# A ring of 18 x tiles, a ring of 4 masks, new instruction orders, and small prefix sums on VectorE

## What was changed

The x tiles lie in one ring of 18 tiles of 128 x 1024, in place of 4 batches of 4; a load waits for the store of the tile 18 loads earlier. Masks and their comparisons go through 4 slots in place of 8. weight_prefix and weight_columns run on VectorE, which reads the weight seeds from PSUM itself; ScalarE's copy of them (weight_seeds_out) is gone. All x tiles of batch 0 are loaded ahead of adj, and the statistics and half of the normalisation of batch 0 are done before or among the preparation of the weights. Every engine has a new order of steps.

```diff
-    XS = 4
-    MB = NT
+    XT = 18
+    MB = 4
-        x_sb = sb("x_sb", [P, XS, CT, N], f32)
+        x_sb = sb("x_sb", [P, XT, N], f32)
...
-                if b >= XS:
-                    sp.wait_ge(x_stored[o], 16 * (b - XS + 1))
+                if b * CT + o >= XT:
+                    old_b, old_o = divmod(b * CT + o - XT, CT)
+                    sp.wait_ge(x_stored[old_o], 16 * (old_b + 1))
...
 GpSimd, each period
-                if is_batch(k + 1):
-                    for i in range(0, 2):
-                        scatter(k + 1, i)
-                if is_batch(k):
-                    for i in range(0, 8):
-                        gather(k, i)
-                if is_batch(k + 1):
-                    for i in range(2, 8):
-                        scatter(k + 1, i)
                 if is_batch(k + 3):
                     inverse_root(k + 3)
+                if is_batch(k + 2):
+                    for i in range(0, 2):
+                        scatter(k + 2, i)
                 if is_batch(k + 1):
-                    weight_prefix(k + 1)
-                    weight_columns(k + 1)
+                    for i in range(0, 5):
+                        gather(k + 1, i)
+                if is_batch(k + 2):
+                    for i in range(2, 8):
+                        scatter(k + 2, i)
+                if is_batch(k + 1):
+                    for i in range(5, 8):
+                        gather(k + 1, i)
...
 VectorE
+            def weight_prefix(b):
...
+                nc.vector.tensor_copy(wsum[0][:, :, PAD:], w).then_inc(s_ws, 1)
...
+                nc.vector.tensor_tensor(wsums[:, :, :], wsum[2][:, :, PAD:], wsum[2][:, :, 0:NT], ALU.add)\
+                  .then_inc(s_ws, 1)
+            def weight_columns(b):
+                dve.wait_ge(s_ws, 4 * b + 4)
+                dve.wait_ge(s_D, b + 1)
+                if b >= 1:
+                    dve.wait_ge(s_row0, 16 * b)
+                nc.vector.tensor_copy(row0[:, 0:1], psT[0:1, 0, 1:2])
+                nc.vector.tensor_tensor(tb[:, :, 0], wsums[:, 1, :], psT[:, 0, 0:1].broadcast_to([P, NT]), ALU.add)
+                nc.vector.tensor_tensor(tb[:, :, RW], wsums[:, 0, :], psT[:, 0, 1:2].broadcast_to([P, NT]), ALU.add)\
+                  .then_inc(s_df, 1)
...
+            for o in range(CT):
+                layer_stats(0, o)
+            mean_and_var(0)
             weights_prep()
...
 VectorE, the end of each new period
+                if is_batch(k - 1):
+                    combined(k - 1, 3)
+                    denominators(k - 1, 1)
+                if is_batch(k):
+                    sum_before(k, 0)
+                if is_batch(k - 1):
+                    for i in range(4, 6):
+                        combined(k - 1, i)
+                if is_batch(k):
+                    sum_before(k, 1)
+                    sum_after(k, 0)
+                    sum_before(k, 2)
+                    weight_prefix(k)
+                    sum_after(k, 1)
+                    weight_columns(k)
+                    sum_before(k, 3)
+                    sum_after(k, 2)
+                if is_batch(k - 1):
+                    combined(k - 1, 6)
+                if is_batch(k):
+                    sum_before(k, 4)
+                    sum_after(k, 3)
...
 TensorE, each new period
+                if is_batch(k - 1):
+                    weight_seeds(k - 1)
+                    seeded += 1
+                if is_batch(k):
+                    y_tile(k, 5)
+                if is_batch(k - 2):
+                    back(k - 2, 0)
+                    turned += 1
                 if is_batch(k):
                     for t in range(6, 8):
                         y_tile(k, t)
...
+                    for t in range(0, 8):
                         seeds(k, t)
                 if is_batch(k + 1):
+                    for t in range(0, 5):
                         y_tile(k + 1, t)
```

More of the change, by code:

```diff
@@ L138, in preln_graph_attention_kernel @@
         iota_i = prep[:, at + 48 + RW:at + 48 + RW + P].bitcast(i32)
+        at += 48 + RW + P
+        ones, minus_ones = prep[:, at:at + P], prep[:, at + P:at + 2 * P]
         psY = ctx.enter_context(nc.psum_tensor("psY", [P, 2, 2, 512], f32))
@@ L205, in is_batch, with x_slot, x_uses @@
             return 0 <= b < NB
[L207 removed]
+        def x_slot(b, o):
+            return (b * CT + o) % XT
+        def x_uses(b, o):
+            return (b * CT + o) // XT + 1
+        PERIODS = range(-3, NB + 5)
         def before_done(b, j):
@@ L255, in load_sorted @@
                   .then_inc(s_rel[i], 16)
[L257 to L267, removed]
+            for o in range(CT):
+                load_x(0, o)
+            for o in range(OT):
+                load_adj(o)
+            for n in range(CT, XT):
+                load_x(n // CT, n % CT)
             sp.wait_ge(s_const, 1)
@@ L271, in _, with next_x @@
             sp.wait_ge(s_zero, 32)
+            def next_x(b, o):
+                if b * CT + o >= XT:
+                    load_x(b, o)
             for k in PERIODS:
-                if is_batch(k):
[L275 to L279, removed]
-                if is_batch(k):
[L281 to L295, removed]
-                if is_batch(k + 1):
-                    for i in range(0, 4):
-                        load_sorted(k + 1, i)
+                if is_batch(k - 3):
+                    for i in range(0, 4):
+                        load_sorted(k - 3, i)
+                if is_batch(k - 5):
+                    for i in range(2, 4):
+                        store(k - 5, i)
+                if is_batch(k):
+                    next_x(k, 0)
+                if is_batch(k - 3):
+                    for i in range(0, 2):
+                        write_table(k - 3, i)
+                    write_row0(k - 3)
+                    write_table(k - 3, 2)
+                if is_batch(k - 4):
+                    store(k - 4, 0)
+                if is_batch(k - 3):
+                    write_table(k - 3, 3)
+                if is_batch(k):
+                    next_x(k, 1)
+                if is_batch(k - 4):
+                    store(k - 4, 1)
+                if is_batch(k):
+                    for i in range(2, 4):
+                        next_x(k, i)
             for o in range(OT):
@@ L523, in relu, with later_normalize, later_h_hi @@
                                      scale=out_scale[:, o:o + 1]).then_inc(s_relu, 1)
+            def later_normalize(b, o):
+                if b > 0 or o >= 2:
+                    normalize(b, o)
+            def later_h_hi(b, o):
+                if b > 0 or o >= 2:
+                    h_hi(b, o)
+            for o in range(2):
+                normalize(0, o)
+                h_hi(0, o)
             w_hi()
@@ L540, in _ @@
[L540 to L545, removed]
-                if is_batch(k + 2):
-                    y_row(k + 2, 1)
-                if is_batch(k + 1):
-                    masks(k + 1, 4)
-                    sign(k + 1, 2)
+                if is_batch(k - 1):
+                    q_row(k - 1, 1)
+                if is_batch(k - 3):
+                    for t in range(2, 4):
+                        relu(k - 3, t)
@@ new lines, in _ @@
+                if is_batch(k):
+                    later_h_hi(k, 0)
+                if is_batch(k - 3):
+                    relu(k - 3, 4)
+                if is_batch(k - 1):
+                    weights(k - 1)
+                if is_batch(k - 3):
+                    relu(k - 3, 5)
+                if is_batch(k):
+                    later_h_hi(k, 1)
+                if is_batch(k - 1):
+                    sign(k - 1, 0)
+                if is_batch(k - 3):
+                    relu(k - 3, 6)
@@ new lines, in _ @@
+                if is_batch(k - 1):
+                    for t in range(0, 2):
+                        masks(k - 1, t)
+                if is_batch(k):
+                    later_h_hi(k, 2)
+                if is_batch(k - 3):
+                    relu(k - 3, 7)
+                if is_batch(k - 1):
+                    for t in range(2, 4):
+                        masks(k - 1, t)
+                if is_batch(k - 2):
+                    r_exp(k - 2)
+                if is_batch(k):
+                    later_normalize(k, 1)
@@ new lines, in _ @@
+                if is_batch(k - 1):
+                    for t in range(4, 6):
+                        masks(k - 1, t)
+                if is_batch(k):
+                    later_h_hi(k, 3)
+                if is_batch(k - 1):
+                    masks(k - 1, 6)
+                if is_batch(k):
+                    later_normalize(k, 2)
+                if is_batch(k - 1):
+                    masks(k - 1, 7)
+                if is_batch(k):
+                    later_normalize(k, 3)
+                if is_batch(k - 2):
+                    second_scaled(k - 2, 0)
@@ new lines, in _ @@
+                if is_batch(k - 1):
+                    sign(k - 1, 1)
```

(194 more changed lines are left out.)

236 lines of the change are left out of this document (31 added, 205 removed).

## What the kernel has to compute

```python
h = jnp.maximum(_layernorm(x, axis=-1), 0.0)          # x: (32, 512, 1024) f32, over the last axis
q = jnp.einsum('c,bcn->bn', wq, h)
k = jnp.einsum('c,bcn->bn', wk, h)
scores = q[:, None, :] + k[:, :, None]
scores = jnp.where(scores > 0, scores, 0.01 * scores)
att = jax.nn.softmax(scores, axis=-1)
agg = jnp.einsum('bcn,bmn->bcm', h, att)
out = jnp.einsum('oc,bcm->bom', adj, agg) + bm[None, :, None]     # adj: (512, 512)
return x + jax.nn.relu(out)
```

## Where the time went without the edit

| what | value |
|---|---|
| median of 3 runs | 1859.79 us (1852.95 to 1860.08) |
| the profiled execution's own time | 1865.32 us |
| its span in the profile | 1863.4 us |
| PE (TensorE) busy | 1488.0 us, 80% |
| DVE (VectorE) busy | 1469.8 us, 79% |
| ACT (ScalarE) busy | 1342.9 us, 72% |
| POOL (GpSimd) busy | 803.5 us, 43% |
| chain that ended last | DMA 38%, POOL 23%, issue 17%, DVE 8%, PE 8%, ACT 3% |
| mean granted TensorE clock | 0.868 |

### Its profile

One profiled execution on the slowest core, in us unless ns is written; L12 is line 12 of the kernel. 1 busy time (PEld: TensorE's weight loads), 2 busy tenths in 40 slices (PEclk: granted clock), 3 DMA queues, 4 the chain that ended last, 5 costly groups with the idle time before them and its releaser, 6 DMA issues.

```text
span 1863.4 us, 27536 instructions
## 1 busy us (share of the span) xinstructions
PE 1488.0 (80%) x8592; PEld 1035.0 (56%) x8592; DVE 1469.8 (79%) x2747; ACT 1342.9 (72%) x2341; POOL 803.5 (43%) x1015
## 2 busy tenths in 40 slices
PE   1888788888888878879888878887788888778953
PEld 1655565565566555556555556655556655556622
DVE  4578788788888789878788878887988788877773
ACT  2568777677777768877777777776877677777753
POOL 1244444453445444445445434544444444433441
PEclk9988899788899888889888889988889988889975
DMA  5067788887887988877988778897778798877776
GB/s 214 30 237 262 302 299 326 318 309 285 308 304 294 340 315 300 304 293 286 342 319 319 284 292 308 300 358 303 274 298 307 273 361 310 295 274 290 268 299 262
DMA packets 150117, 543.48 MB, mean 292 GB/s; under 512 B 18098, under 2 KB 18098, under 8 KB 133588
## 3 DMA queue, kind: packets, MB, share of 16 engines
q1 hardware_dynamic: 90756, 338.27, 48.2%
q0 software_dynamic: 57344, 202.93, 29.6%
q10 hardware_dynamic: 1872, 0.53, 0.2%
HBM read 271.59 MB, written 270.08 MB: 291 GB/s over the span
## 4 chain that ended last, share of the span: by engine, by line
DMA 38%; POOL 23%; issue 17%; DVE 8%; PE 8%; ACT 3%; SPq 3%; POOLq 0%; ACTq 0%; DVEq 0%
DMA ysort<-yst,rank 12%; POOL gat L399 12%; DMA tab<-tb 12%; DMA tb<-ysort 9%; POOL ysort L388 6%; DMA out_dram<-x_sb 4%; PE psY L900 4%; DVE x_sb L712 3%; DVE tb L739 2%; DVE tb L728 2%; POOL wsum L361 2%; SPq L254 1%; PE psC L918 1%; ACT psT L522 1%; PE psT L940 1%
## 5 line engine op out<-in xcount | busy, mean ns | idle before, releaser
L900 PE MATMUL psY<-w_sb,h_sb 128*128 128x257 f16 x6144 | 711.6, 275 | 18.4 <-DVE h_sb L639 18.4
L900 PEld LDWEIGHTS psY<-w_sb,h_sb 128*128 128x128 f16 x6144 | 602.5, 98 | 176.0 <-issue 88.1
L918 PE MATMUL psC<-yst,mask 128*128 128x512 f32 x1024 | 527.6, 660 | 39.4 <-ACT mask L503 39.3
L388 POOL DMA_INDIRECT ysort<-yst,rank x256 | 270.9, 1058 | 373.4 <-DVE rank L678 295.3
L940 PE MATMUL psT<-ident,gat 128*128 128x128 f32 x1024 | 225.4, 374 | 198.3 <-DVE x_sb L712 173.6
L399 POOL DMA_INDIRECT gat<-tab,ri x256 | 289.7, 1132 | 167.8 <-issue 143.6
L918 PEld LDWEIGHTS psC<-yst,mask 128*128 128x128 f32 x1024 | 208.5, 216 | 271.7 <-issue 216.8
L661 DVE SCALAR_TENSOR_TENSOR junk_d<-qrow,yst,tie 128x1024 int8<-128x1024 f32 x256 | 316.5, 1282 | 0.0
L480 ACT ACTIVATE junk_a<-qrow,kcol,qk_scale 128x1024 int8<-128x1024 f32 x256 | 314.5, 1231 | 0.0
L940 PEld LDWEIGHTS psT<-ident,gat 128*128 128x128 f32 x1024 | 163.9, 193 | 251.7 <-issue 225.2
L508 ACT ACTIVATE gat<-gat,bco 128x512 f32<-128x512 f32 x256 | 172.7, 712 | 164.0 <-DVE bco L698 164.0
(11 more groups left out here) (87 smaller groups left out, 1050.0 us busy)
## 6 DMA issues: line engine op xcount, KB each, us to landing
tab<-tb SPq DMA_DIRECT2D x128, 1032.0 KB, 7.3
tb<-ysort SPq DMA_DIRECT2D x128, 516.0 KB, 5.9
x_sb<-in_x_dram SPq DMA_DIRECT2D x128, 512.0 KB, 6.9
out_dram<-x_sb SPq DMA_DIRECT2D x128, 512.0 KB, 8.3
ysort<-yst,rank POOLq DMA_INDIRECT x256, 8.7
gat<-tab,ri POOLq DMA_INDIRECT x256, 8.6
gat<-in_adj_dram SPq DMA_DIRECT2D x4, 256.0 KB, 8.7
tab<-row SPq DMA_DIRECT2D x32, 2.0 KB
```

The costliest lines, as they stand in the source:

```text
L388: nc.gpsimd.indirect_dma_start(ysort, bass.IndirectOffsetOnAxis(ap=rank[:, t:t + 1], axis=0), yst[:, t, :], None).then_inc(s_scat[t], 16)
L900: step = nc.tensor.matmul(psY[:, t % 2, j, 0:WB], h_sb[:, hp, c, t * P:(t + 1) * P], w_sb[:, wp, c, j * WB:(j + 1) * WB], start=(c == 0 an ...
L918: step = nc.tensor.matmul(psC[:, i, :], mask[:, t % MB, i, :], yst[:, t, 1:O + 1], start=(t == 0), stop=(t == NT - 1))
```

## Measured

Run time went up by 4.0%.

The changed kernel takes 1931.24 us (1927.03 to 1941.51, 4 runs) against 1859.93 us: a ratio of 1.040 with a 95% interval of 1.035 to 1.045, so it is slower by 4%.

A forecast was written before the change was run, and what follows sets the result against it. The prediction took one loop per batch through GpSimd, DMA queues and VectorE as the bound; 31 turns at minus 0.3 us and 8 us from the prologue made 1860 into about 1842 us, between 1775 and 1905.

The forecast's parts named there:

- The loop through GpSimd and VectorE: Once per batch, table write to prefix sums, 53.9 us; 4 to 5 us shorter before the scatters, overall even or a microsecond shorter.
- The sums: VectorE's prefix sums, joined by four combined rows (2.7 us) and small operations (1.5 to 2 us): 12.0 us becomes about 16.5.
- TensorE's second loop: Weight seeds wait for small sums, then three y tiles (2.8 us each), transposes, q's spread; ends within a microsecond of the sums.
- The other side: VectorE waits for TensorE's weight seeds and late gathers, 1.5 us a turn, giving about 1890 us; chance of slower 0.36.
- Moving the small operations off GpSimd: Small prefix sums and columns go from GpSimd to VectorE; worth nothing itself, since they came after the scatters.
- The prologue: Work before the loop: statistics no longer wait behind the weights' preparation, estimated to save 5 to 10 us once.

## Looking back

### Why the prediction was wrong

The change was forecast at 1842 us (1775 to 1905) and took 1931 us, against 1860 us before. The main cause of the slowdown is TensorE's clock behind an idle time that now stands on the path that closes the turn. TensorE waits 4.0 us a turn for the small sums. In the kernel before it waited 3.0 us there, but the batch's y tiles had run by then; now three of them stand behind the wait. The first of them was slow in 23 of 24 turns and took 4.80 us in the mean in place of 2.84 us; in two turns its granted clock was 0.62 and 0.50 of full speed, the second being the lower of the clock's two levels, against 1.00 in tiles that run without a gap. q, the ranks, the scatters and the gathers of the next turn wait for that tile. With 28 unused matmuls in the idle time and no other difference the kernel took 1875.8 us, 55 us less, and the tile 2.84 us in 21 of 25 turns.

The Trainium skill, page "TensorE: Matmul & The Clock Gate", section "HAM oscillation — how this bites in real kernels", describes the same thing for a kernel that waits for transfers: after an idle gap the array starts the next burst at half its clock, and every burst pays again. This trace agrees, at 0.50 in one of the two tiles and a mix of both levels (0.62) in the other; the wait here is for VectorE.

The table splits a turn of each kernel in two, as means over its middle turns: the stretch of sums, from the first sum to q's maximum, and the rest, through ranks, scatters, gathers and reload to the next first sum.

| kernel | time, us | turn, us | first sum to q's maximum | q's maximum to next first sum |
|---|---|---|---|---|
| before | 1859.9 | 55.2 | 12.9 | 42.2 |
| changed | 1931.2 | 58.0 | 19.0 | 39.0 |
| changed, unused matmuls in the wait | 1875.8 | 55.8 | 16.9 | 38.9 |
| changed, one y tile ahead of the weight seeds | 1837.1 | 54.9 | 15.9 | 39.0 |
| changed, all gathers ahead of the last six scatters | 1879.6 | 56.1 | 20.2 | 36.0 |
| changed, second denominators behind the first sums | 1821.0 | 54.2 | 20.7 | 33.5 |

The clock's 2.1 us lie wholly in the stretch of sums. Without them a turn is about as long as before, 4.0 us more in the sums and 3.3 us less in the rest, about as the forecast had it (4.5 us more and 4 to 5 us less).

Point by point:

- **The loop through GpSimd and VectorE comes out even.** The first half held: from q's maximum to the next first sum the turn shown became 38.2 us in place of 41.8 us, 3.6 us less (3.2 us in the mean), where 4 to 5 us had been forecast. It is less in part because the second denominators stand ahead of the sums and wait 4.8 us a turn for the gathers that were put behind the scatters, where they had waited 3.0 us before: with these denominators behind the first sums the stretch was 33.5 us.
- **The sums become about 16.5 us in place of 12.** They became 18.3 us up to q's maximum in the turn shown. The combined rows cost what was forecast, 2.7 us, and the small operations 1.1 us in place of the estimated 1.5 to 2 us; what was missing are waits of two adds (1.10 and 1.25 us) for ScalarE behind the y tiles.
- **TensorE's second loop ends within a microsecond of the sums, with y tiles at 2.8 us.** This is the step that failed. The loop was seen, but its first tile was priced at the rate of tiles that run without a gap, and that TensorE would wait 4.0 us ahead of it was not worked out. That tile cost 2.0 us more a turn in the mean, of the 2.8 us by which a turn grew (55.2 to 58.0 us).
- **The other side: 1.5 us of waits a turn, about 1890 us.** The waits named did come: VectorE waited for the second half of the gathers 1.8 us a turn longer than before, and about 0.4 us for the weight seeds. With the clock put right the wait for the gathers was as long as in the changed kernel, 4.8 us a turn, and that kernel's 1875.8 us lies near this figure. What was missing is the wait on the other side, TensorE's for VectorE's small sums, and the clock behind it.
- **Moving the small operations off GpSimd is worth nothing itself.** It was worse than nothing: with the prefix sums alone put back on GpSimd the kernel took 1882.7 us, 49 us less than with them on VectorE, since they no longer stood behind VectorE's first sums: the weight seeds went out 3.2 us after the first sum in place of 4.8 us.
- **The prologue gives 5 to 10 us.** It gave 16 us up to q of the first batch, which came at 52.2 us in place of 68.6 us, and 24 us up to the first sum.

The dependence behind the idle time is shown from two sides. With one y tile moved ahead of the weight seeds the kernel took 1837.1 us, and the idle time was gone. In the kernel before, weight seeds moved ahead of the last two y tiles made 2075.6 us, with 8.4 us of idle time in the turn shown and 8.07 us for two tiles that take 5.53 us elsewhere.

The late gathers are a second cost on the same closed path: with all eight ahead of the last six scatters the kernel took 1879.6 us, 52 us less, though the tile stayed slow in 18 of 24 turns. The savings of these changes, 55, 94, 52 and 110 us, overlap and are no shares of the 71 us. The tile moved ahead and the denominators moved back took 1833.1 us together, more than the second alone. They shorten different stretches, but together TensorE's own work carries 49% of the chain that ended last, against 23% in the changed kernel. What stays open is how the rest of the slowdown divides between the late gathers and the dependence itself, since no run put the gathers early with the unused matmuls in place. The two rings, of x tiles and of masks, were not tried alone; the traces show no harm from them: VectorE's statistics waited 7 us in all for x in place of 33 us, and ScalarE 12 us in 19 waits for a free mask.

### What to carry to other kernels

When a matmul stage is put behind a wait on another engine, price its first microseconds at the lower clock, and look whether that stage lies on the path that closes the turn: here 4 us of idle time cost 2 us more a turn. Put independent matmuls, which the order already holds, ahead of the wait (one y tile was worth 94 us here). An order that shortens one stretch of a loop is judged by the sum of all its stretches: 3.2 us a turn won in the gathers stood against 6.1 us lost in the sums.

### What the hardware showed that I had not expected

Unused work made the kernel faster: 28 extra matmuls a turn took 55 us off 1931 us, with TensorE's mean granted clock over the profiled execution up from 0.84 to 0.883.

Landing times moved with the order, with sizes unchanged: from issue to landing a scatter took 8.7 us in the median before and 3.9 us after, a table write 7.3 and 4.1 us, and the reload of sorted rows 5.9 and 8.8 us. The reload fell to 5.8 us when all gathers were put ahead of the last scatters, so that they no longer ran beside it; what shortened the other two was not tested. Durations of transfers taken from one order are no price for another. The prediction took table write, scatter and reload as fixed, and for the gathers put together 30 to 90 us more had been forecast from such durations; 52 us less was measured.
